# Routing and scatter moved into the second attention of a vision tower, experts writing the output

**Profile.** One profiled execution on the slowest core, in us unless ns is written; L12 is line 12 of the kernel. 1 busy time (PEld: TensorE's weight loads), 2 busy tenths in 40 slices (PEclk: granted clock), 3 DMA queues, 4 the chain that ended last, 5 costly groups with the idle time before them and its releaser, 6 DMA issues. The chain is left out here.

```text
span 3933.6 us, 94558 instructions
## 1 busy us (share of the span) xinstructions
PE 3110.8 (79%) x31912; PEld 1886.4 (48%) x31913; DVE 1990.0 (51%) x3476; ACT 1675.8 (43%) x2849; POOL 1646.6 (42%) x2850
## 2 busy tenths in 40 slices
PE   4977898887888888975999999999967200799986
PEld 2434454444444444443565555555637100577763
DVE  8984665556555555543454444444534400344445
ACT  3324555555555555552555555555530000344441
POOL 5763565556555545551222222222230177333331
PEclk8996988879788777776999999999975555899995
DMA  6422343334333333330111111111125332111126
GB/s 245 175 73 77 119 128 114 116 105 130 105 116 120 105 105 116 105 115 25 52 58 54 55 57 54 54 55 57 58 63 188 137 102 92 48 52 52 51 57 211
DMA packets 276023, 373.65 MB, mean 95 GB/s; under 512 B 68695, under 2 KB 190679, under 8 KB 274295
## 3 DMA queue, kind: packets, MB, share of 16 engines
q1 hardware_dynamic: 256855, 305.49, 25.5%
q0 software_dynamic: 13952, 33.79, 2.5%
q10 hardware_dynamic: 4896, 29.52, 1.8%
HBM read 292.29 MB, written 76.13 MB: 94 GB/s over the span
## 5 line engine op out<-in xcount | busy, mean ns | idle before, releaser
L934 POOL TENSOR_TENSOR lsh_scr<-lsh_scr,lsh_nmb 128x507 f32<-128x507 f32 x512 | 584.2, 1173 | 272.7 <-DMA lsh_nmb<-maxima 272.4
L1389 DVE TENSOR_REDUCE att_nmx<-att_s 128x6 f32<-128x1014 f32 x256 | 311.4, 1217 | 417.8 <-PE att_s L1158 417.8
L832 DVE SCALAR_TENSOR_TENSOR lsh_scr<-lsh_fac,lsh_s 128x2028 f32<-128x2028 bf16 x128 | 290.2, 2267 | 221.7 <-PE lsh_s L583 221.7
L738 ACT ACTIVATE lsh_scr<-lsh_scr 128x1014 f32<-128x1014 f32 x256 | 267.8, 1046 | 298.3 <-POOL lsh_scr L934 298.3
L754 ACT ACTIVATE lsh_fac<-lsh_f,lsh_col 128x507 bf16<-128x507 f32 x512 | 349.6, 683 | 74.7 <-PE lsh_f L596 72.1
L1304 ACT ACTIVATE att_prob<-att_s 128x1014 f32<-128x1014 f32 x256 | 260.0, 1016 | 214.7 <-PE att_s L1158 212.9
L1815 POOL DMA_INDIRECT expert_rows<-moe_ys,moe_ids x176 | 170.1, 967 | 286.8 <-DVE moe_ys L1923 271.7
L840 DVE TENSOR_REDUCE lsh_nm<-lsh_scr 128x12 f32<-128x2028 f32 x128 | 289.2, 2260 | 0.2
L1835 PE MATMUL moe_x<-ident,moe_xs 128*128 128x128 f32 x176 | 48.4, 276 | 275.2 <-DMA moe_xs<-t_sorted 275.2
L594 PE MATMUL lsh_f<-lsh_bits 32*128 32x169 bf16 x1024 | 175.5, 255 | 103.5 <-ACT lsh_fac L754 101.4
L1153 PE MATMUL att_s<-att_kp,att_qp 32*128 32x169 f32 x2048 | 223.1, 336 | 30.5 <-issue 26.3
(11 more groups left out here) (252 smaller groups left out, 7339.1 us busy)
## 6 DMA issues: line engine op xcount, KB each, us to landing
lsh_nmb<-maxima SPq DMA_DIRECT2D x128, 676.0 KB, 4.2
lsh_nmb<-maxima SPq DMA_DIRECT2D x256, 169.0 KB, 4.5
att_rsb<-deviations SPq DMA_DIRECT2D x71, 338.0 KB, 3.3
att_rb<-reciprocals SPq DMA_DIRECT2D x64, 338.0 KB
tok_blk<-in_xblk SPq DMA_DIRECT2D x14, 896.0 KB, 5.8
t_sorted<-tok_zeros ACTq DMA_DIRECT2D x22, 516.0 KB, 3.6
moe_xs<-t_sorted SPq DMA_DIRECT2D x176, 64.5 KB
hT<-in_ximg ACTq DMA_DIRECT2D x8, 1352.0 KB, 23.5
```

The costliest lines, as they stand in the source:

```text
L738: fn(p[:, 2 * x:2 * x + 2, :], p[:, 2 * x:2 * x + 2, :], ACT.Exp, scale=scale).then_inc(sem("exp"), 1)
L832: nc.vector.scalar_tensor_tensor(scr[s.mod(1, 2)][im][:], fac[im][:], 30.0, ps_s[:, :, 0:3 * T], ALU.add, ALU.mult).then_inc(sem("stt"), 1)
L934: nc.gpsimd.tensor_tensor(v, v, nmb[im][:, :, j, :], ALU.add).then_inc(sem("sub"), 1)
L1389: nc.vector.tensor_reduce(nmx[im][:, :, 32 * j + D:32 * j + D + 33:32].rearrange("p x j -> p j x"), ps_s[:, j:j + 2, 0:3 * T].rearrange("p ...
```

**Old kernel.**

| what | value |
|---|---|
| median of 3 runs | 3951.18 us (3946.02 to 3974.68) |
| profiled execution | 3935.38 us, span 3933.6 us |
| PE busy in the span | 3110.8 us (79%) |
| second attention, 1760 to 2940 us | PE 1058.96, DVE 545.82, ACT 582.59, POOL 323.46 us busy; granted clock 0.93 |
| routing, 3120 to 3360 us | PE 0 us, POOL 20.79 to 29.61 us in each 40 us; granted clock 0.50 |
| experts, 3440 to 3480 us | PE 38.49 of 40 us; granted clock 1.00 |
| combination, 3840 to 3880 us | PE 27.66 of 40 us; granted clock 0.50 |
| a 128x128 transpose | 273 ns in the experts, 471 ns in the combination |

**Task.**

```python
h = tokens(x)                                    # 128 x 169 x 128
h = h + lsh_attention(layernorm(h))
h = h + ffn(layernorm(h))

def ffn(x):                                      # x: 128 x 169 x 128
    o = attention(x, 8 heads) @ Wo + bo
    t = (layernorm(x + o) * ln1_g + ln1_b).reshape(b * s, d)
    probs = softmax(t @ gate_W + gate_b)         # 8 experts
    idx, gw = argmax(probs), max(probs)
    hid = gelu(t @ W1[idx] + b1[idx])            # 128 -> 512
    return (hid @ W2[idx] + b2[idx]) * gw        # 512 -> 128
```

**Modification.** The last part of the second attention puts tokens on partitions: per image the output projection is computed with the normalised heads as weights (two groups of heads, plus the normed input through an identity; the last 41 tokens of both images share one tile), and eight extra columns give the gate's logits. Variance is a square and a row sum; argmax, weight, rank and destination are computed pair by pair with small VectorE operations, and ranks by a running count per expert (every expert has its own region of the buffer). The rows are scattered by GpSimd within the step; each row is 258 wide: normed features, residual, destination number, gate weight. The residual's tokens are turned by TensorE (`tokens`) after a copy of the pair's part of `hT` by DMA. The routing and the combination are gone; the experts' setup finds each tile's expert and first row, and zeroes the ends of the regions.

In the experts the first matmul has the weights `w1` of the tile's expert, loaded for each tile, as its stationary side, so that the hidden tile comes out with features on partitions and needs no transposes; ScalarE evicts the transposed rows with the norm's gain and bias; and the result is multiplied by the weight, added to the residual and scattered to the output.

```diff
 def ffn_attention(...):
                 def output(s):
-                    for g in range(2):
-                        last = mm(g0[:, 0:N2], woc[:, g, :], oh[p][:, g, :], start=g == 0, stop=g == 1)
+                    if s.has(-3):
+                        pe.wait_ge(sem("oh"), s.i - 2)
+                        o, x = oh[s.mod(-3, 2)], xh[s.mod(-3, 6)]
+                        for im in range(2):
+                            out = g0[:, (im + 1) * EX:(im + 2) * EX]
+                            for g in range(2):
+                                mm(out, o[:, 2 * g + im, 0:128], woc[:, g, :], start=g == 0, stop=False)
+                            mm(out, x[:, im, 0:128], ident_x[:], start=False, stop=True)
+                        for k in range(3):
+                            for im in range(2):
+                                w = o[:, 2 * k + im, 128:TP] if k < 2 else x[:, im, 128:TP]
+                                last = mm(g0[64 * im:64 * im + 64, 0:EX], w, woc[:, k, :] if k < 2 else ident_x[:],
+                                          start=k == 0, stop=k == 2)
+                    if s.has(-6):
+                        pe.wait_ge(sem("hot"), (s.i - 5) * HOT_OPS)
+                        for k in range(4):
+                            last = mm(g0[:, YW:YW + 4 * NE], (upper, ones)[k > 0][:], hot[s.mod(-6, 2)][:, 3 - k:7 - k, :],
+                                      start=k == 0, stop=k == 3)
+                def tokens(s):
...
+                    for im in range(2):
+                        h = hc[p][:, im * T:(im + 1) * T]
+                        mm(g0[64 * im:64 * im + REM, 0:E], h[:, 128:T], ident[:], start=True, stop=True)
+                        last = mm(g0[:, (im + 1) * E:(im + 2) * E], h[:, 0:128], ident[:], start=True, stop=True)
-                def variance2(s):
-                    mm(g0[:, 0:N2], mean_w[:], sqr2[:], start=True, stop=True).then_inc(sem("var2"), 1)
...
+                def scatter(s):
...
+                    for c in range(3):
+                        nc.gpsimd.indirect_dma_start(
+                            sorted_dram[:, :], bass.IndirectOffsetOnAxis(ap=dest[p][:, c:c + 1], axis=0),
+                            rows[p][:, c, :], None).then_inc(sem(f"sent{p}"), 16)
-def route(...):
...
-def combine(...):
...
 def experts(...):
+                for e in range(NE):
+                    nc.gpsimd.indirect_dma_start(
+                        sorted_dram[:, :], bass.IndirectOffsetOnAxis(ap=after_last[:, e:e + 1], axis=0),
+                        zeros[:], None).then_inc(sem("ended"), 16)
                 def load(s, k):
-                    after(sp, sem("ids"), s - 3)
-                    sp.dma_start(xs[k][:], sorted_dram[bass.ds(s * 128, 128), :]).then_inc(sem(f"load{k}"), 16)
+                    e = sp.value_load(tile_expert[0:1, bass.ds(s, 1)], min_val=0, max_val=NE - 1)
+                    row = sp.value_load(tile_row[0:1, bass.ds(s, 1)], min_val=0, max_val=ZERO_ROW)
+                    after(sp, sem("h"), s - 3)
+                    sp.dma_start(w1[k][:], w1_dram[:, bass.ds(e * FF, FF)]).then_inc(sem(f"w1{k}"), 16)
+                    hold(sp, sem("pass"))
+                    after(sp, sem("ys"), s - 3)
+                    sp.dma_start(xs[k][:], sorted_dram[bass.ds(row, 128), :]).then_inc(sem(f"load{k}"), 16)
...
                 def step(s, c, quarter):
                     if has(s + 2):
-                        first(s + 2, k % 2, c + 2)
-                    turn_hidden(s, k % 2)
+                        first(s + 2, (k + 2) % 4, quarter + (k + 2) // 4)
                     if has(s + 3):
                         turn_rows(s + 3, (k + 3) % 4, quarter + (k + 3) // 4)
-                    if has(s - 1):
-                        second(s - 1, (k + 1) % 2, c - 1)
+                    second(s, k % 2, c)
...
                 def result(s, k, quarter, c):
                     dve.wait_ge(sem("y"), s + 1)
-                    nc.vector.tensor_tensor(ys[k][:], ps_y[k % 2][:, 0:E], b2_sb[:, bass.ds(e * E, E)],
-                                            ALU.add).then_inc(sem("ys"), 1)
+                    nc.vector.tensor_tensor(sums[k % 2][:], ps_y[k % 2][:, 0:E], b2_sb[:, bass.ds(e * E, E)],
+                                            ALU.add).then_inc(sem("sums"), 1)
+                    dve.wait_ge(sem("sums"), s + 1)
+                    nc.vector.scalar_tensor_tensor(ys[k][:], sums[k % 2][:], xs[k][:, ROW - 1:ROW], xs[k][:, E:2 * E],
+                                                   ALU.mult, ALU.add).then_inc(sem("ys"), 1)
```

More of the change, by code:

```diff
@@ L39 @@
 SLOTS = TILES + NE - 1
-CT = 13
-NC = TILES // CT
 BODY = 8
 DUMP = BODY * 128
-ROW = E + 1
+ROW = 2 * E + 2
+CAP = NT + 128
+ZERO_ROW = NE * CAP
+SPARE_ROW = ZERO_ROW + 128
+SORTED_ROWS = SPARE_ROW + 3 * 128
 EPS_TOK, EPS_LN = 1e-7, 1e-5
@@ L256, in _ @@
                     last.then_inc(sem("cor"), 1)
[L257 to L261, removed]
             @block.gpsimd
@@ L975, in ffn_attention @@
     RV = N2 // VC
+    NV = VC + 3
     BATCHES = PAIRS + 7
     WQ = 32 * 4
+    EX = E + NE
+    YW = 3 * EX
+    GATE_OPS = 4
+    HOT_OPS = 4
+    DEST_OPS = 5
     with ExitStack() as ctx:
@@ L1003, in ffn_attention @@
         rb = [n.sb(f"rb{p}", [128, 2, N2]) for p in range(2)]
[L1004 to L1007, removed]
+        oh = [n.sb(f"oh{p}", [128, 4, TP]) for p in range(2)]
+        yl = [n.sb(f"yl{p}", [128, YW + 4 * NE]) for p in range(3)]
+        sqr2 = n.sb("sqr2", [128, 3, E])
+        lg, ex, eqi, place = (n.sb(x, [128, 3, NE]) for x in ("lg", "ex", "eqi", "place"))
+        top, pick, total, spot = (n.sb(x, [128, 3]) for x in ("top", "pick", "total", "spot"))
+        hot = [n.sb(f"hot{p}", [128, 7, NE], BF16) for p in range(2)]
+        dest = [n.sb(f"dest{p}", [128, 3], U32) for p in range(3)]
+        rows = [n.sb(f"rows{p}", [128, 3, ROW]) for p in range(3)]
+        hc = [n.sb(f"hc{p}", [128, N2]) for p in range(2)]
         g0, g1 = n.ps("g0", [128, 512]), n.ps("g1", [128, 512])
@@ L1011, in ffn_attention @@
         ps_o = n.ps("o", [128, 2, 512])
-        LEAD, LAG, LOOP0 = 4, 5, 8
+        LEAD, LAG, LOOP0 = 4, 6, 8
+        first_of, valid_of, base_of = lanes[:, 0:3, :], lanes[:, 3:6, :], lanes[:, 6, :]
+        spare_of = [lanes[:, 7 + p, 0:3] for p in range(3)]
         def two(ap):
@@ L1038, in _ @@
                 pe.wait_ge(sem("loaded"), 1)
+                nc.tensor.matmul(g1[:, 0:1], wo[:], col[:, 4:5], start=True, stop=True).then_inc(sem("wb"), 1)
+                pe.wait_ge(sem("gain"), 2)
+                nc.tensor.matmul(g0[:, 0:NE], center_x[:, 0:E], ident_x[:, E:EX], start=True, stop=True)
+                nc.tensor.matmul(g0[:, NE:2 * NE], bwide[:], gw[:], start=True, stop=True).then_inc(sem("cg"), 1)
+                pe.wait_ge(sem("folds"), 2)
                 for g in range(2):
-                    nc.tensor.matmul(g0[:, g * E:(g + 1) * E], woT[:, g, :], center_w[:], start=True, stop=True)
@@ L1048, in _ @@
-                nc.vector.tensor_copy(woc[:], g0[:, 0:2 * E].rearrange("p (g e) -> p g e", g=2))
-                nc.vector.tensor_tensor(boc[:, 0:1], g1[:, 0:1], col[:, 5:6], ALU.add).then_inc(sem("bo"), 1)
-                cleared = (*xh, *qp, *kp, *vm, *vr, *nmx)
+                dve.wait_ge(sem("loaded"), 1)
+                nc.vector.tensor_copy(upper[:], bwide[:]).then_inc(sem("upper"), 1)
+                nc.vector.tensor_scalar(ident_x[:, E:EX], gw[:], col[:, 6:7], None, ALU.mult).then_inc(sem("gain"), 1)
@@ new lines, in _ @@
+                dve.wait_ge(sem("bwide"), 1)
+                nc.vector.tensor_scalar(bwide[:], bwide[:], col[:, 7:8], None, ALU.mult).then_inc(sem("gain"), 1)
+                dve.wait_ge(sem("wb"), 1)
+                nc.vector.tensor_tensor(woT[:, 0, D:D + 1], g1[:, 0:1], col[:, 5:6], ALU.add).then_inc(sem("folds"), 1)
+                dve.wait_ge(sem("cg"), 1)
+                nc.vector.tensor_copy(center_x[:, E:EX], g0[:, 0:NE]).then_inc(sem("folds"), 1)
+                nc.vector.tensor_tensor(c0[:], g0[:, NE:2 * NE], c0[:], ALU.add)
@@ L1106, in step @@
                         until(sp, sem("xh"), i + 2, PAIRS)
[L1107 to L1116, removed]
+                        sp.dma_start(rsb[p][:], std_dram[p, 0:N2].rearrange("(o c) -> o c", o=1).broadcast_to(
+                            [128, N2])).then_inc(sem(f"rsb{p}"), 16)
+                    if s.has(-4):
+                        p = s.mod(-4, 2)
+                        after(sp, sem("h1"), i - 5)
+                        sp.dma_start(hc[p][:], h_of(i - 4)).then_inc(sem(f"hc{p}"), 16)
+                    if s.it is None and i == PAIRS:
+                        sp.wait_ge(sem("h1"), PAIRS // 2)
+                        for dst, src in weights:
+                            sp.dma_start(dst, src).then_inc(sem("weights"), 16)
                 steps(sp, LEAD, LAG, LOOP0, step)
-                for p in range(2):
-                    sp.wait_ge(sem(f"out{p}"), 16 * (PAIRS // 2))
```

(181 more changed lines are left out.)

517 lines of the change are left out of this document (134 added, 383 removed).

**Effect.** Slower: a run takes 6.0% more time than it did.

The changed kernel took 4194.08 us (median of 4 runs, 4170.88 to 4221.83) against 3952.24 us before: ratio 1.0604, 95% interval 1.0509 to 1.0699. The profiled execution has a span of 4168.7 us against 3933.6 us.

What follows compares the result with a forecast made beforehand. It took TensorE to bound the second attention and a closed row-buffer loop to pace the experts: 3951 + 130 - 402 + 25 - 105 + 450 = 4049 us; predicted 4050 us, 8 in 10 between 3910 and 4180.

Steps and rivals of the forecast that it cites:

- The weight loads: Experts: the experiments' rival that traffic of the added weight loads, 256 KB a tile, sets the pace; no chance given.
- the round of the loop: Experts: every tile passes a closed loop of second matmul, VectorE, load, transpose and hand-offs; 5.2 us likeliest.
- This term: Experts: 176 tiles take 915 us where they took 464, +450 us.
- hand-offs: Experts, between the links of each tile's closed loop: some 0.4 us a tile.
- a sagging clock: Experts: TensorE idle half the round lowers the granted clock, adding up to 1 us to 4.6 us a tile.
- Second attention: Second attention, bounded by TensorE: net +2.1 us a pair, over 64 pairs +130 us.
- The output: Second attention: the new output streams 1632 columns a pair where the old streamed 676, about 3.3 us.
- turning the own rows: Second attention, on TensorE: adds about 1.0 us a pair.
- Routing and combination: Routing disappears, -402 us, leaving 25 us before the experts; the combination at the end disappears, -105 us.

**Why the direction was right and the size wrong.**

The forecast was 4050 us, slower by some 100 us; it became 4194 us.

- **The main cause of the slower time, forecast and shown.** In the changed experts a row buffer holds residual and weight until the tile's result is written. With four buffers the load of tile s+4 therefore waits for result s, while TensorE transposes tile s+4 ahead of second matmul s+1: one tile per round of second matmul, VectorE, load, transpose. The experts took 1029.1 us instead of 464.4 us (+564.7 us). With eight row buffers, and nothing else changed, they took 468.4 us, the granted clock was 1.00 instead of 0.70, and the kernel ended at 3619.89 us, 0.921 of the kernel before. The weight loads, 256 KB for each tile, are not the cause: without them the changed kernel took 4180.36 us, hardly less than its 4194.08 us with them.
- **The step that failed: the round of the loop, put at 5.2 us, was 5.85 us, because a link was left out.** This term, +450 us in the forecast and +565 us measured, is 115 of the 137 us by which the profiled spans missed the forecast (+235 against +98 us). The sum was: second matmul 1.06, VectorE 0.6, load 2.2, transpose 0.3, hand-offs 0.4, and 0.6 us for a sagging clock. Left out was a register load: TensorE fetches the tile's expert number only behind the row transpose, 100.5 / 176 = 0.57 us in which it neither transposes nor multiplies. The forecast had taken TensorE's part of the loop to be matmuls alone. Fetching the number at the beginning of the step took the experts from 1029.1 to 871.1 us: more than the gap itself, since the second matmul then also took less time, 268.9 us instead of 304.4 us. The other terms were nearly right, 5.28 us measured for 5.16. VectorE took 0.64 us, the load 2.1 us (median from issue to landing), and some 0.4 us are left for hand-offs. The second matmul took 1.73 us and the transpose 0.375 us; with eight row buffers, at the upper clock level, they took 1.15 and 0.273 us, so the clock cost 0.68 us of the round, about what was put in.
- **The clock, forecast to sag.** It did, to 0.70 on average, with the tiles' second matmuls at 2.07 us where they ran at the lower level, 1.2 GHz, and 1.15 us at the upper, 2.4 GHz. Doing the first matmul twice, in TensorE's idle time, raised it to 0.87 and took the experts from 1029.1 to 966.1 us, though it is more work. The Trainium skill, page "TensorE: Matmul & The Clock Gate", section "HAM oscillation — how this bites in real kernels", tells of the same in a matmul kernel whose wait for each tile's DMA lowered the clock tile after tile. The trace agrees: the second matmuls took 304.4 us at a mean clock of 0.70, and 157.7 / 1092 x 1408 = 203 us at 1.00 once the wait was gone.
- **Second attention, forecast +130 us, measured +141 us.** TensorE's busy time per pair rose by 1.9 us (2.1 forecast), and the period by 1.77 us, from 16.55 to 18.33 us; the small operations on VectorE and GpSimd, 222 and 175 us busy in 400 us, were far from filling it. Start and tail added 29 us that the forecast did not have. That the busy time came out so close is in part luck. The output took 3.2 us a pair as forecast (3.3), but turning the own rows took 115.6 / 63 = 1.8 us by its groups instead of 1.0, and the rank matmuls, 0.4 us, were not in the sum; as the groups' times overlap on TensorE, its busy time rose by less than they add up to.
- **Routing and combination, forecast -402, +25 and -105 us,** measured -402.3, +15.7 and -104.8 us. Moving the routing into the attention pays in itself: 507 us leave, 157 us come.
- **Not forecast and not explained: +20.5 us ahead of the second attention,** where the code did not change but for the clearing of the sorted buffer. The granted clock up to there was 0.82 on average against 0.84 before. No experiment takes it apart. The five profiled executions with the changed code in front took 1803.9 to 1826.2 us for this stretch, all more than the one of the kernel before, 1786.9 us; a single execution of it does not tell how much of this is spread.

**What to carry to other kernels.**

When a buffer gets a second, later reader, count the loop anew: last reader, load, first reader, and how many steps of the slowest engine lie between them; here four buffers of 129 KB let one tile through per round of the loop, and eight gave back 561 us. In a closed loop everything that stands in the engine's program between its links counts, register loads too, and the profile shows these only as issue. A serial loop with a DMA in it can cost more than its links, because the idle matmul engine also loses its clock: here 0.70 in the loop and 1.00 without it.

**What the runs showed of the hardware.**

The transpose behind a row load of 129 KB started 2.08 us after the issue of the load, and the one behind the first load of 64.5 KB, in the kernel before, 2.00 us after it: twice the bytes cost hardly any time. The scatters of the results, 64 KB each and issued by GpSimd, landed 2.2 us after their issue (median). The Trainium skill, page "DMA: Bandwidth & Descriptors", section "Anatomy of one DMA — SWDGE (gpsimd) path", gives a fixed part of about 2.0 us for one DMA of the GpSimd path, whatever its size. The scatters' 2.2 us agree with it; the row loads are issued by SyncE, a path that this section does not speak of.

More work made the kernel faster: with the first matmul done twice, the granted clock went from 0.70 to 0.87, and the experts took 966.1 instead of 1029.1 us.

Loading one number from SBUF into a TensorE register kept it from issuing for about 0.57 us a tile, and moving that to another place in the step saved 0.90 us a tile.
